# Expert down products in whole row blocks and 64-row halves, and one more batch of lookups added up by TensorE

## The diff under test

The hidden rows are put in another order in memory. Per pair of experts there are four blocks of 128 rows that belong to one expert each, and one block with 64 rows of either; the last 16 rows of all eight experts form block 10. The down products of a pair are two 64-row products, in the upper and the lower half of the rows, and four of 128 rows, for each token tile; banks 2 and 3 take the two experts. Block 10 is multiplied by the scores ahead of its product (`spread`, `share`, `lift`), so `gather` adds that part without a scale. The ring has 9 buffers in place of 6. Batch 1 joins batch 0 in adding both halves of the lookup weights on TensorE. The lists of all four engines are new, and some semaphores are merged.

```diff
-PIECE = [(e, n) for e in range(E8) for n in range(first(e), last(e) + 1)]
+SHARED = 10
+REST = 16
+def start_of(pair):
+    return 5 * pair + (pair > 1)
+def rows_of(n):
+    if n == SHARED:
+        return [e * I + I - REST + h for e in range(E8) for h in range(REST)]
+    pair, k = divmod(n - (n > SHARED), 5)
+    if k == 0:
+        return [(2 * pair + a) * I + 2 * P + h for a in range(2) for h in range(P // 2)]
+    return [(2 * pair + (k - 1) // 2) * I + (k - 1) % 2 * P + h for h in range(P)]
+PARTS, RING = 9, 9
...
-        SUMMED = (0,)
+        SUMMED = (0, 1)
...
+            def spread(b, _):
+                act.wait_ge(sem("score_ready"), b + 1)
...
+                act.activation(wide[:, :].rearrange("p (s r) -> p s r", r=REST), score[:, b % 2, :].unsqueeze(2).broadcast_to([P, 2 * E8, REST]),
+                               ACT.Copy).then_inc(sem("wide_ready"), 1)
...
+            def lift(b, _):
+                m = b * NB + SHARED
+                v.wait_ge(sem("av_ready"), m + 1)
+                v.wait_ge(sem("share_psum"), b + 1)
+                v.tensor_tensor(av[m % RING], av[m % RING], ps[:, 2, 256:512], ALU.mult).then_inc(sem("lifted"), 1)
...
+                if e is None:
+                    i = v.tensor_tensor(macc[:, :, :], y, macc[:, :, :], ALU.add)
...
-            def down(b, e):
-                m = b * E8 + e
-                pe.wait_ge(sem("av_ready"), b * NB + last(e) + 1)
-                bank = DOWN_BANK(b, e)
-                claim(bank, "y3_used", m + 1)
+            def share(b, _):
+                pe.wait_ge(sem("wide_ready"), b + 1)
+                claim(2, "lifted", b + 1)
                 for t in range(2):
-                    for n in range(first(e), last(e) + 1):
-                        i = mm(ps[:, bank, t * D:t * D + D], av[:, (b * NB + n) % 6, t * P:t * P + P],
-                               ld["dn"][:, PIECE.index((e, n)), :], n == first(e), n == last(e))
-                i.then_inc(sem("y3_psum"), 1)
+                    i = pe.transpose(ps[:, 2, 256 + t * P:256 + t * P + P], wide[:, t * P:t * P + P], ident[:, :])
+                i.then_inc(sem("share_psum"), 1)
+            def down(b, k):
+                if k == 2:
...
+                pair = k - (k > 2)
+                m, n = b * PARTS + 2 * pair + (pair > 1), start_of(pair)
+                pe.wait_ge(sem("av_ready"), b * NB + n + 3)
+                claim(2, "y3_used", m + 1)
+                claim(3, "y3_used", m + 2)
+                for t in range(2):
+                    for a in range(2):
+                        row = slice(64 * a, 64 * a + 64)
+                        mm(ps[:, 2 + a, t * D:t * D + D], av[(b * NB + n) % RING][row, t * P:t * P + P],
+                           ld["dn"][row, n, :], True, False)
+                    for a in range(2):
+                        if a and t == 0:
+                            pe.wait_ge(sem("av_ready"), b * NB + n + 5)
+                        for u in (n + 1 + 2 * a, n + 2 + 2 * a):
+                            i = mm(ps[:, 2 + a, t * D:t * D + D], av[(b * NB + u) % RING][:, t * P:t * P + P],
+                                   ld["dn"][:, u, :], False, u == n + 2 + 2 * a)
+                        if t:
+                            i.then_inc(sem("y3_psum"), 1)
```

More of the change, by code:

```diff
@@ L28, with expert_of, final_part @@
 NB = E8 * I // P
[L31 to L43, removed]
-PIECE = [(e, n) for e in range(E8) for n in range(first(e), last(e) + 1)]
+SHARED = 10
[10 more added lines that the diff above has]
+PARTS, RING = 9, 9
+def expert_of(k):
+    return None if k == 4 else k - (k > 4)
+def final_part(n):
+    if n == SHARED:
+        return 4
+    pair, k = divmod(n - (n > SHARED), 5)
+    return 2 * pair + (pair > 1) + (k > 2)
 AH, MK = 50, 6
@@ L82 @@
-gate3.13 down3.2 gate3.14 down3.3 gate3.15 gate3.16 down3.4 down3.5 gate3.17 gate3.18 gate3.19 gate3.20 down3.6
-down3.7
+like0.4 pick0.0 block0.11 pick0.1 onehots0.0 like0.5 block0.12 block0.13 token0.0 token0.1 token0.2 token0.3 token0.4
+token0.5 like0.6 token0.6 token0.7 block0.14 mix0.0 pick1.0 pick1.1 onehots1.0 like0.7 turn_20.0 block0.15 query0.0
+turn_q0.0 by_query0.0 token1.0 by_query0.1 token1.1 by_query0.2 token1.2 by_query0.3 neg_max0.0 token1.3 score0.0
+token1.4 score0.1 value0.0 token1.5 score0.2 token1.6 value0.1 token1.7 score0.3 mix1.0 value0.2 value0.3 out_turn0.0
@@ new lines @@
+turn_21.0 query1.0 attend0.0 project0.0 turn_q1.0 pick2.0 by_query1.0 pick2.1 turn_30.0 by_query1.1 gate0.0 gate0.1
+gate0.2 by_query1.2 onehots2.0 gate0.3 gate0.4 route10.0 by_query1.3 gate0.5 route20.0 gate0.6 gate0.7 gate0.8 down0.0
+neg_max1.0 gate0.9 score1.0 gate0.10 token2.0 score1.1 value1.0 token2.1 score1.2 token2.2 value1.1 token2.3 score1.3
+share0.0 token2.4 gate0.11 down0.1 gate0.12 value1.2 token2.5 gate0.13 down0.2 token2.6 value1.3 token2.7 gate0.14
+out_turn1.0 gate0.15 mix2.0 attend1.0 gate0.16 pick3.0 project1.0 pick3.1 onehots3.0 gate0.17 gate0.18 turn_22.0
@@ new lines @@
+gate0.19 down0.3 gate0.20 turn_31.0 query2.0 route11.0 gate1.0 gate1.1 turn_q2.0 token3.0 route21.0 gate1.2
+by_query2.0 down0.4 by_query2.1 gate1.3 token3.1 gate1.4 by_query2.2 gate1.5 token3.2 gate1.6 by_query2.3 token3.3
+gate1.7 gate1.8 gate1.9 neg_max2.0 down1.0 score2.0 gate1.10 token3.4 score2.1 value2.0 token3.5 gate1.11 token3.6
+share1.0 score2.2 token3.7 gate1.12 value2.1 score2.3 mix3.0 value2.2 gate1.13 down1.1 gate1.14 turn_23.0 down1.2
+query3.0 value2.3 gate1.15 out_turn2.0 turn_q3.0 gate1.16 attend2.0 by_query3.0 project2.0 gate1.17 down1.3 gate1.18
@@ new lines @@
+by_query3.1 gate1.19 turn_32.0 gate1.20 route12.0 by_query3.2 gate2.0 gate2.1 route22.0 by_query3.3 gate2.2 down1.4
+gate2.3 gate2.4 neg_max3.0 gate2.5 gate2.6 score3.0 down2.0 score3.1 value3.0 gate2.7 gate2.8 score3.2 value3.1
+gate2.9 gate2.10 value3.2 score3.3 share2.0 gate2.11 down2.1 value3.3 gate2.12 out_turn3.0 gate2.13 down2.2 gate2.14
+attend3.0 gate2.15 project3.0 gate2.16 gate2.17 down2.3 gate2.18 gate2.19 turn_33.0 gate2.20 down2.4 gate3.0 route13.0
+gate3.1 route23.0 gate3.2 gate3.3 gate3.4 gate3.5 gate3.6 gate3.7 gate3.8 down3.0 gate3.9 gate3.10 gate3.11 share3.0
@@ L84 @@
+gate3.12 down3.1 gate3.13 down3.2 gate3.14 gate3.15 gate3.16 gate3.17 down3.3 gate3.18 gate3.19 gate3.20 down3.4
 """,
     "act": """
[L86 to L89, removed]
@@ L100 @@
[L100 to L102 removed]
+soft0.0 block0.9 soft0.1 onehots0.0 block0.10 block0.11 like0.4 block0.12 soft1.0 soft1.1 like0.5 like0.6 block0.13
+onehots1.0 norms1_b0.0 block0.14 like0.7 turn_20.0 block0.15 turn_q0.0 neg_max0.0 prob0.0 prob0.1 soft2.0 prob0.2
@@ new lines @@
+prob0.3 prob0.4 keep0.0 keep0.1 prob0.5 prob0.6 prob0.7 keep0.2 keep0.3 norms1_b1.0 turn_21.0 soft2.1 attend0.0
+turn_q1.0 norms3_b0.0 turn_30.0 silu0.0 silu0.1 silu0.2 onehots2.0 silu0.3 route10.0 silu0.4 silu0.5 silu0.6 route20.0
+silu0.7 silu0.8 neg_max1.0 prob1.0 prob1.1 soft3.0 half2.0 prob1.2 prob1.3 spread0.0 keep1.0 half2.1 prob1.4 prob1.5
+half2.2 silu0.9 half2.3 keep1.1 silu0.10 half2.4 prob1.6 prob1.7 silu0.11 keep1.2 half2.5 half2.6 silu0.12 keep1.3
+silu0.13 half2.7 silu0.14 attend1.0 silu0.15 soft3.1 silu0.16 onehots3.0 norms1_b2.0 silu0.17 turn_22.0 silu0.18
@@ new lines @@
+silu0.19 norms3_b1.0 silu0.20 turn_31.0 route11.0 silu1.0 half3.0 turn_q2.0 silu1.1 silu1.2 route21.0 silu1.3 half3.1
+silu1.4 silu1.5 half3.2 silu1.6 half3.3 silu1.7 silu1.8 neg_max2.0 silu1.9 prob2.0 prob2.1 half3.4 spread1.0 prob2.2
+prob2.3 keep2.0 half3.5 silu1.10 half3.6 prob2.4 prob2.5 half3.7 keep2.1 prob2.6 prob2.7 silu1.11 keep2.2 silu1.12
+silu1.13 norms1_b3.0 turn_23.0 keep2.3 silu1.14 turn_q3.0 attend2.0 silu1.15 silu1.16 silu1.17 norms3_b2.0 silu1.18
+turn_32.0 silu1.19 silu1.20 route12.0 silu2.0 silu2.1 silu2.2 route22.0 silu2.3 silu2.4 neg_max3.0 silu2.5 silu2.6
@@ L103 @@
+prob3.0 prob3.1 spread2.0 prob3.2 prob3.3 silu2.7 silu2.8 keep3.0 prob3.4 keep3.1 prob3.5 silu2.9 keep3.2 silu2.10
+prob3.6 prob3.7 silu2.11 keep3.3 silu2.12 silu2.13 silu2.14 attend3.0 silu2.15 silu2.16 silu2.17 norms3_b3.0 silu2.18
+turn_33.0 silu2.19 silu2.20 route13.0 silu3.0 silu3.1 silu3.2 route23.0 silu3.3 silu3.4 silu3.5 spread3.0 silu3.6
+silu3.7 silu3.8 silu3.9 silu3.10 silu3.11 silu3.12 silu3.13 silu3.14 silu3.15 silu3.16 silu3.17 silu3.18 silu3.19
+silu3.20
 """,
     "dve": """
-weight0.0 weight0.1 best1.0 groups0.0 place0.0 place0.1 pair1.0 place0.2 weigh0.0 place0.3 weigh0.1 where1.0 weigh0.2
@@ L121 @@
-gather3.3 times3.12 times3.13 times3.14 times3.15 gather3.4 times3.16 times3.17 gather3.5 times3.18 times3.19
-times3.20 gather3.6 gather3.7 moe_out3.0
+weight0.0 weight0.1 best1.0 groups0.0 place0.0 where1.0 place0.1 place0.2 pair1.0 weigh0.0 place0.3 weigh0.1 best1.1
+weigh0.2 place0.4 place0.5 weigh0.3 pair1.1 weigh0.4 place0.6 where1.1 place0.7 weigh0.5 weigh0.6 weight1.0 weigh0.7
+best2.0 weight1.1 norms10.0 pair2.0 groups1.0 rope0.0 place1.0 place1.1 max0.0 weigh1.0 place1.2 max0.1 weigh1.1
@@ new lines @@
```

(113 more changed lines are left out.)

76 lines of the change are left out of this document (15 added, 61 removed).

## The computation

```python
# lookup: indices and softmax weights of 8 heads x 8 picks per token
wd = down_embed[indices]
wu = up_embed[indices]
h = jax.nn.softmax(scores, axis=-1) * gelu_new(jnp.einsum('bnd,bnhkd->bnhk', x, wd))
out = jnp.einsum('bnhk,bnhkd->bnd', h, wu)

# experts: scores (B, S, 8), E = 8, I = 336
for e in range(E):
    g = jnp.einsum('bsh,ih->bsi', hidden_states, gate_w[e])
    u = jnp.einsum('bsh,ih->bsi', hidden_states, up_w[e])
    y = jnp.einsum('bsi,hi->bsh', jax.nn.silu(g) * u, down_w[e])
    out = out + scores[..., e:e + 1] * y
```

## The kernel as it stood

| | |
|---|---|
| median of 3 runs | 401.76 us (398.6 to 402.22) |
| profiled execution | 395.57 us, span 393.8 us |
| PE busy | 362.4 us (92%) |
| DVE busy | 296.2 us (75%) |
| ACT busy | 203.7 us (52%) |
| POOL busy | 102.5 us (26%) |
| chain that ended last | PE 73%, DVE 18%, ACT 5%, issue 4% |
| mean granted TensorE clock | 0.948 |

### One profiled run, no edit

The page is one execution under the profiler, slowest core; times in us unless marked ns, Lnnn a source line. Parts: engine busy times, 40 slices in busy tenths (PEclk is TensorE's granted clock), DMA queues, the critical chain, the costliest instruction groups (busy, mean ns, idle before and its releaser), DMA issues.

```text
span 393.8 us, 8554 instructions
## 1 busy us (share of the span) xinstructions
PE 362.4 (92%) x3080; PEld 293.9 (75%) x3080; DVE 296.2 (75%) x1223; ACT 203.7 (52%) x411; POOL 102.5 (26%) x243
## 2 busy tenths in 40 slices
PE   8988889999965679699999999999999999999996
PEld 6967665578944467477787988787787876787995
DVE  6899789899998798789998879997227652345643
ACT  3563447720521047257786256668763679736421
POOL 5810203001630015426142783221326100020000
PEclk9999999985596669999999999999999999999999
DMA  7990000000032000000000000000000000000000
GB/s 239 334 347 2 2 2 3 0 2 2 0 103 86 2 0 4 0 2 2 1 2 2 2 0 2 2 13 2 2 2 0 2 17 0 2 2 13 2 0 14
DMA packets 6007, 11.95 MB, mean 30 GB/s; under 512 B 1869, under 2 KB 4429, under 8 KB 5454
## 3 DMA queue, kind: packets, MB, share of 16 engines
q1 hardware_dynamic: 5966, 11.41, 8.3%
HBM read 10.89 MB, written 0.52 MB: 29 GB/s over the span
## 4 chain that ended last, share of the span: by engine, by line
PE 73%; DVE 18%; ACT 5%; issue 4%; POOL 0%; DVEq 0%; POOLq 0%
PE ps L1266 69%; DVE mx L1172 2%; PE ps L1548 2%; DVE tix L1002 1%; DVE Y L1098 1%; DVE Xb L1108 1%; DVE top L995 1%; ACT probs L724 1%; ACT L625 1%; PE ps L1607 1%; ACT Sb L529 1%; DVE Xb L1085 1%; DVE xnb L1232 1%; DVE Gb L952 1%; DVE Sb L831 0%
## 5 line engine op out<-in xcount | busy, mean ns | idle before, releaser
L1266 PE MATMUL ps<-dnb,Sb 128*128 128x128 f32 x448 | 55.8, 277 | 0.2
L1266 PEld LDWEIGHTS ps<-dnb,Sb 128*128 128x128 f32 x448 | 53.6, 192 | 3.2 <-issue 1.1
L1266 PEld LDWEIGHTS ps<-Y,Xb 128*128 128x128 f16 x640 | 44.5, 166 | 9.8 <-issue 6.5
L625 ACT ACT_TABLE_LOAD x38 | 48.8, 1283 | 0.7
L1266 PE MATMUL ps<-Y,Xb 128*128 128x32 f16 (+1 forms) x640 | 46.9, 239 | 1.8 <-DVE Xb L1108 1.2
L767 ACT ACTIVATE Sb<-ps 128x256 f32<-128x256 f32 x84 | 31.1, 381 | 32.4 <-PE ps L1266 32.1
L529 ACT ACTIVATE Sb<-ps 128x256 f32<-128x256 f32 (+2 forms) x54 | 26.3, 493 | 37.4 <-PE ps L1266 20.4
L1266 PE MATMUL ps<-ctxTb,sb_guT 128*128 128x256 f32 x168 | 43.1, 388 | 0.7 <-DVE Sb L1242 0.6
L1232 DVE SCALAR_TENSOR_TENSOR xnb<-ps,score,xnb 128x128 f32<-128x128 f32 x56 | 17.0, 346 | 35.4 <-PE ps L1266 35.4
L1266 PE MATMUL ps<-Xb,sb_guT 128*128 128x256 f32 x168 | 41.6, 386 | 0.4 <-DVE Sb L1242 0.4
L1108 DVE TENSOR_TENSOR Xb<-elT,grid 128x2048 f16<-128x2048 f16 x32 | 39.4, 1239 | 1.6 <-PE ps L1266 1.2
(11 more groups left out here) (289 smaller groups left out, 660.1 us busy)
## 6 DMA issues: line engine op xcount, KB each, us to landing
sb_guT<-in_guT SPq DMA_DIRECT2D x1, 2688.0 KB
dnb<-in_dn SPq DMA_DIRECT2D x1, 1792.0 KB
simb<-in_w_q SPq DMA_DIRECT2D x1, 1024.0 KB, 6.5
simb<-in_w_qT SPq DMA_DIRECT2D x1, 1024.0 KB, 7.5
Gb<-in_dft SPq DMA_DIRECT2D x2, 256.0 KB, 3.2
Gb<-in_ctx SPq DMA_DIRECT2D x1, 512.0 KB, 3.6
sb_x<-in_x SPq DMA_DIRECT2D x1, 512.0 KB, 5.0
sb_downT<-in_downT SPq DMA_DIRECT2D x1, 512.0 KB, 9.6
```

Of the source, the lines that this page charges most:

```text
L625: act.activation(sm[:, 63:64], tg[:, 0:1], func).then_inc(sem("table_ready"), 1)
L1266: return pe.matmul(o, l, r, start=start, stop=stop)
```

## Forecast, written ahead of the run

TensorE was taken to bound the kernel from about 200 us to the end. From 401.8 us, -10 for the down products, +1 for the lookup and +1 for waits gave about 393.8 us, range 387 to 401.

## Timing with the edit

The kernel now needs 4.8% more time.

| | before | changed |
|---|---|---|
| median, first comparison | 400.18 us | 416.87 us |
| ratio, 95% interval | | 1.048 (1.041 to 1.055) |
| median, a later comparison | 401.87 us | 414.60 us, ratio 1.035 (1.022 to 1.048) |
| profiled execution, span | 393.8 us | 413.8 us |
| PE busy | 362.4 us | 380.0 us |

The change makes the kernel slower.

A forecast was written before the change was run, and what follows sets the result against it.

The forecast's parts named there:

- +1 for waits: Down products need banks 2 and 3 at once, against lookup and attention; such waits and the longer last product cost 1 us.
- The lookup's step: Batch 1's lookup: doubled products give TensorE 9 us more, idle time takes perhaps two thirds, VectorE sheds 3.3; net loss 1 us.
- The down step: Down products, mostly from about 200 us on: TensorE time 44 us in place of 55.8, gain 12, of which 10 counted.
- The price of 80 ns: Products on separate row groups overlap: one of 32 rows and 256 columns costs 80 ns, against 257 ns over all rows.
- Where TensorE bounds: From about 200 us to the end TensorE bounds the kernel, busy 39.48 and 40.00 us of two 40 us windows.
- The way to the other side that was named: Batch 1's lookup: 9 us of narrow products on the path, low clock 4 us: about 405 us; chance of slower 0.10.

## Looking back

### Why the prediction was wrong

The prediction was 393.8 us, as the sum of -10 us for the down products, +1 for the lookup and +1 for waits. The measured medians were 400.18 us before and 416.87 after.

- **Main cause: the stretch of batch 0's scores, where TensorE gets batch 1's lookup products in a new order.** Between the first query-key product of batch 0's attention and the residual sum after batch 1's lookup, TensorE is given 256 narrow products where there were 112, and this part went from 36.1 to 43.4 us. With 32 products of 512 columns put among the narrow ones in both kernels, which brings the mean clocks to 0.957 and 0.954, it took 36.6 us before and 45.0 after: 8.4 of the 14.0 us by which these two kernels differ. TensorE was busy for 10.4 us more there, and its idle time shrank by 2.0 us. The clock of this part still differed (0.95 and 0.88), which can be worth 3.6 of the 8.4 us at most.
- **The lookup's step failed at "the idle time takes up perhaps two thirds", with a net loss of 1 us.** The price of a narrow product was about right, 73 ns foretold and 17.58 / 256 = 69 ns measured. But in the plain traces idle time took up 4.6 of 8.7 us, and the granted clock of the part fell from 0.79 to 0.66, at which the other products took 3.2 us more: the part lost 7.3 us. The products did take up the waits for VectorE's maxima (4.8 us before, 0.8 after). But the new list puts four lookup stages and not three behind the first score product, where TensorE then has no pause.
- **What the second series costs and what the new order costs do not add up, and are not separated.** With the second series alone on the kernel before, this part took 44.8 us, and the whole gave a ratio of 1.007 (0.9975 to 1.0158). With the second series taken out of the changed kernel, it took 44.3 us, as TensorE then idled for 12.3 us of it, chiefly on VectorE. So either one alone lengthens the part as much as both. These are single traces, and one with the changed kernel's own instructions took 47.9 us there at a clock of 0.52.
- **The down step failed at its size, "70 ns for a 64-row instruction", and the gain of 10 us was a loss of 3.6.** The count was right (400 instructions for 448). But the down products kept TensorE busy for 52.2 us in place of 55.8, and the new transposes for 1.6, a gain of 2 us where 12 were foretold. The 64-row products stand in groups of two between 128-row ones. The part after batch 1's lookup, at the full clock throughout, took 234.9 us before and 238.5 after; with the same products over all 128 rows it took 234.8 us, and the down products 48.9. From this I estimate 148 ns for a 64-row instruction: halving the rows cost 3.7 us in place of saving 7. The Trainium skill, TensorEngine Tiling (Array Packing), Key Properties, says that a change of tiling mode drains TensorE. The runs agree, as TensorE was 4.5 us less busy without these changes of form; no run tells the drain from an overlap that failed to come. The price of 80 ns from which I had estimated came from groups of sixteen row-tile products in a row.
- **Fewer instructions did not shorten the last part either.** Even with full rows TensorE was busy for 220.84 us there against 224.26 before, 3.4 us less, and idle for 14.0 against 10.6 us. I had put these waits at 1 us with the longer last product. Which of the claims on two banks, of the ring and of the new lists made them was not tried.
- **The new early lists were left out of the sum, and so was the clock's own spread.** In the two profiled executions the first query product came 9.1 us later; some 5 us of it is a fall of the granted clock at 55.7 us, in a stretch whose products are the same in both. Of eleven traces with the same products up to there it came in three, all of the changed kernel or a variant of it; three others had a shorter fall at 28 to 34 us, two of them of the kernel before. So it is not shown to be the change's, and its cause is open. The early order itself cost little: with the old one put back, batch 0's residual sum came at 109.7 us, but the first query product only at 125.9 us, against 126.3 to 127.4 in traces with the new order and without that fall. Two traces of the kernel before with products added in batch 1's lookup had it at 125.1 and 125.5 us.
- **Where TensorE bounds, the reading was right:** after batch 1's lookup it is busy for 225.3 of 238.5 us. The way to the other side that was named (all narrow products on the path, and a lower clock) came in part, 7.3 us in place of 9 + 4, and it was priced with the gain of 10 us kept, at 405 us.

### What to carry to other kernels

Idle time of an engine takes up new work only where the new work is ready: read it between the events that release the work, not as a share of a window. Price a row-tiled product by a trace in which the tile shape changes as often as it will; here two 64-row products between 128-row ones cost more than the same two over all 128 rows (238.5 against 234.8 us for the part that held 32 such groups). Where one kernel's executions spread by 8 us with the granted clock, compare stretches at the same clock, or give both kernels the same filling work.

### What the runs showed of the hardware beyond what was expected

TensorE can be busy and still be granted 1.2 GHz: with the second series alone it was busy for 41.33 of 44.8 us at a mean grant of 0.54, 15.5 us of it with products of 16 columns. Thirty-two products of 512 columns among the narrow ones brought the low time between the two residual sums from 30.7 to 13.7 us in the changed kernel.

The narrow products themselves lose nothing by it. In the changed kernel 64 of them took 4.38 us in a window at 1.2 GHz and again in one at 2.4 GHz, 68 ns each (instructions that touch Y alone):

```profile
150.00:160.00 10.00, 4.38 (x64) 4.34 (x64) 0.00 (x0) 0.00 (x0) 0.50 0.01 2
...
165.00:175.00 10.00, 4.38 (x64) 4.22 (x64) 0.00 (x0) 0.00 (x0) 1.00 0.01 2
```

What the low clock cost fell on the products around them: the 204 others of that part took 22.3 us at a clock of 0.66 and 26.8 us at 0.52, with the same instructions.
